# A graph network on one core: blocks of 128 nodes in place of 125, and the tile counts that go with them

## The chip, the cores and the metric

The kernel runs on one core of a Trainium2 chip. The metric is the time of one execution on the device in microseconds (us), from the first to the last instruction with what lies around it; lower is better. Engines are named as the profile names them: PE (TensorE matmul), PEld (TensorE weight load), DVE (VectorE), ACT (ScalarE), POOL (GpSimd), SP (SyncE, which here only issues DMAs).

## The reference, cut to what matters

The graph has 12,500 nodes with 64 features and 212,500 edges, sorted by their destination. The reference is, with layernorm(.) over the features:

```
h  = relu(layernorm(x))
agg = segment_sum(h[src] + edge_attr, dst)              # aggregation 0, GIN layer
h  = batchnorm(relu(agg @ W1 + b1) @ W2 + b2)
x1 = x + h
h  = relu(layernorm(x1))
deg = segment_sum(1, dst) incl. one more self loop ; dis = deg ** -0.5
h  = relu(segment_sum((h @ W11)[src] * dis[src]*dis[dst], dst) + b11)   # aggregation 1, GCN layer
h  = relu(segment_sum((h @ W12)[src] * dis[src]*dis[dst], dst) + b12)   # aggregation 2, GCN layer
out = x1 + (h - mean(h)) / sqrt(var(h) + eps) * ln_w + ln_b             # mean, var over all
```

So there are three passes that each add, for every node, rows of its neighbours. The edges are drawn at random and are the same in all three.

## The kernel before, in words

**Blocks and tiles.** Nodes are cut into 100 blocks of PN = 125. A block is a column block j of the node table (nodes on the partitions, X[p, j, :]) and, as destination, a tile (or window) of 125 nodes.

**The dense part.** For the first 58 (pass 0) or 69 (passes 1 and 2) tiles of destinations (DENSE) the sum over neighbours is done as a product with a matrix of edge counts: one tile needs 100 matmuls, one for each block of sources, with 125 x 125 counts in fp8 as weights and a moving operand of 193 (passes 0, 1) or 192 (pass 2) columns, which hold a node's 64 features in three bf16 pieces and in passes 0 and 1 a column of ones (line 1123). They accumulate in one PSUM bank; DVE folds the three pieces (1007), PE turns the result (1216) and DVE adds it to the accumulator `acc` (1031).

**Building the counts.** The counts of a tile are built once, in 25 runs of SUB = 5 destination nodes (NSUB): for each run DVE makes a 128 x 300 one-hot of the sources' blocks (964), ACT a 128 x 125 indicator of their places within a block (1224), and PE multiplies them (1100). Two runs share a PSUM bank, the last one of the 25 has its own; there are two banks. ACT packs a pair's result into fp8 counts (1237, 125 x 500, the odd run 125 x 300) and stores a finished tile to DRAM (1243). Pass 0 builds its 58 tiles; pass 1 builds 13 (11 new ones, and the last two of pass 0 again) and loads the other 56; pass 2 loads all 69, 1.6 MB each (1333).

**The sparse part.** The edges come in 166 groups of 1280 and a rest of 20. What lies beyond the dense tiles is gathered: POOL issues ten indirect DMAs for a group (1310), each of 128 rows of the node table, and PE multiplies them with a selection matrix (1147). Pass 0 has 71 groups and the rest to gather, passes 1 and 2 have 53 and the rest. Four groups' worth of buffers (NSLOT) let POOL run ahead: the gathers of a group wait for PE's matmuls of the group four before. The edge features of all 167 groups are added in pass 0 by the matmuls of line 1140.

**The order** on each engine is written out ahead by `make_plan`, which gives each piece of work a due time in units of an application slot: NAP = 25 slots for a tile, AP_STEP = 4 matmuls of line 1123 in each, runs and groups spread evenly between them.

**Around the passes.** Before pass 0: layernorm in four quarters of 25 blocks (for two of them ACT works tile by tile, lines 789 and 826, for the others DVE), the search for each run's edges (14 columns of 128 runs, by halves of 8 and 6), and their keys (lines 641 to 702). Between pass 0 and 1: batch norm, x1, layernorm and the node table again. Each transfer with nodes on its partitions goes in two pieces (`bands`): partitions 0 to 111, and 112 to 124.

## Time and profile before

| | us |
|---|---|
| median of 3 runs | 4215.72 (4210.96 to 4217.71) |
| the profiled execution | 4205.96 |
| its span | 4204.6 |

| engine | busy, share of the span | what it does most |
|---|---|---|
| PE | 2959.2 (70%) | 19,600 matmuls of line 1123 |
| PEld | 2738.8 (65%) | their weights |
| POOL | 1838.3 (44%) | 1,776 indirect DMAs |
| DVE | 1532.0 (36%) | one-hots, selections, pieces of the edge features |
| ACT | 1343.9 (32%) | indicators and packing of the counts |

The stages, from the first instruction: preparation to about 130 us, pass 0 to 1685, the work between to 1790, pass 1 to 3010, pass 2 and the end to 4204.6. The busy time of PE counts a matmul from its start to a modelled end, and consecutive matmuls overlap, so 70% is not 70% of what PE could do. In the chain of waits the word "issue" is time in which an engine waited for nothing that the profile shows, and "another core or an unknown queue" a wait whose releaser it does not know (there is no other core here).

### The profile page before, as it was taken

What the parts mean: (1) busy time and instruction counts of PE and PEld (TensorE: products, weight loads), DVE (VectorE), ACT (ScalarE), POOL (GpSimd) and SP (SyncE); (2) the same over time, 40 slices, a digit from 0 to 9 for tenths busy, and PEclk for the clock granted to TensorE, in tenths of its full rate; (3) what the DMA queues carried; (4) which work ended last, traced back from release to release, by engine and by line L of the source; (5) the groups of instructions that cost most, each with busy time, mean ns of one, the idle gap of its engine ahead of it and who ended that gap; (6) DMA issues with size and microseconds to landing.
All of it is one profiled execution on the core that took longest, in us unless ns stands there. A gap on an engine that the chain in (4) does not pass through costs nothing.

```text
span 4204.6 us, 67333 instructions
## 1 busy us (share of the span) xinstructions
PE 2959.2 (70%) x26318; PEld 2738.8 (65%) x26318; DVE 1532.0 (36%) x3805; ACT 1343.9 (32%) x3271; POOL 1838.3 (44%) x1833
## 2 busy tenths in 40 slices
PE   1477787777777778457767777777857777777777
PEld 0366776666666667446667767766756666666667
DVE  9466665566565666511122222221101111111112
ACT  6465665566565665531112212221000000000001
POOL 6555444445444452144443444434244444444441
PEclk9788888889888899678887788877877878777888
DMA  4344444434344444423333333333633333333334
GB/s 118 85 124 121 121 123 119 117 120 125 109 120 115 120 136 136 138 98 122 120 108 105 128 125 107 121 104 120 191 115 117 120 118 118 118 123 114 131 118 130
DMA packets 336527, 506.63 MB, mean 120 GB/s; under 512 B 276302, under 2 KB 279620, under 8 KB 310365
## 3 DMA queue, kind: packets, MB, share of 16 engines
q1 hardware_dynamic: 263564, 287.98, 21.7%
q0 software_dynamic: 57952, 89.89, 9.6%
q10 hardware_dynamic: 14690, 124.33, 7.7%
q8 instruction: 219, 3.59, 0.4%
q14 instruction: 102, 0.84, 0.1%
HBM read 364.94 MB, written 137.13 MB: 119 GB/s over the span
## 4 chain that ended last, share of the span: by engine, by line
PE 57%; another core or an unknown queue 18%; issue 11%; ACT 8%; DVE 5%; DMA 0%; DVEq 0%; SPq 0%; ACTq 0%; POOL 0%; POOLq 0%
PE psum L1123 38%; PE psum L1100 7%; ACT arena L1237 4%; PE psum L1147 4%; PE psum L1140 3%; ACT arena L1224 2%; PE psum L1076 1%; DVE arena L964 1%; PE psum L1216 1%; PE psum L1163 1%; PE psum L1160 1%; PE psum L1212 0%; DVE arena L990 0%; ACT arena L826 0%
## 5 line engine op out<-in xcount | busy, mean ns | idle before, releaser
L1310 POOL DMA_INDIRECT arena<-table,srcT x1770 | 1760.2, 994 | 2120.9 <-PE psum L1147 1518.2
L1123 PE MATMUL psum<-arena 125*125 125x193 bf16 (+1 forms) x19600 | 2367.4, 270 | 340.1 <-issue 305.8
L1123 PEld LDWEIGHTS psum<-arena 125*125 125x125 fp8e4 x19600 | 2164.5, 154 | 426.3 <-issue 387.0
L1237 ACT ACTIVATE arena<-psum 125x500 uint16<-125x500 f32 (+1 forms) x923 | 661.8, 717 | 1277.0 <-PE psum L1100 678.9
L1100 PE MATMUL psum<-arena 128*125 128x300 f16 x1775 | 577.1, 327 | 465.3 <-ACT arena L1237 205.7
L964 DVE TENSOR_SCALAR arena<-iota,keyT,oddT 128x300 f16<-128x300 f16 x1775 | 582.9, 356 | 253.5 <-PE psum L1100 137.4
L1100 PEld LDWEIGHTS psum<-arena 128*125 128x125 fp8e4 x1775 | 266.1, 150 | 552.5 <-issue 306.9
L1224 ACT ACTIVATE arena<-iota,modT 128x125 uint8<-128x125 f16 x1775 | 600.7, 389 | 13.2 <-DVE arena L1060 9.2
L1292 ACT ACTIVATE cneg<-cst 125x1 f32<-125x1 f32 x25 | 5.1, 203 | 1146.6 <-DVE arena L1051 996.6
L974 DVE SCALAR_TENSOR_TENSOR arena<-relT,psum 128x960 bf16<-128x960 f16 x272 | 310.1, 1140 | 0.0
L997 DVE TENSOR_REDUCE arena<-psum 96x65 f32<-96x195 f32 (+1 forms) x275 | 97.5, 354 | 518.0 <-PE psum L1147 375.0
L1007 DVE TENSOR_REDUCE arena<-psum 125x64 f32<-125x192 f32 x196 | 68.6, 350 | 575.4 <-PE psum L1123 287.8
L990 DVE TENSOR_TENSOR arena<-arena 128x650 f32<-128x650 f32 x334 | 274.1, 821 | 3.2 <-issue 2.5
L1140 PE MATMUL psum<-arena 128*96 128x195 bf16 x1662 | 203.1, 274 | 0.1
L1216 PE MATMUL psum<-ident,arena 125*64 125x125 f32 x196 | 61.8, 315 | 183.2 <-DVE arena L1007 107.9
L1006 DVE COPY cnt<-psum 125x1 f32<-125x1 f32 x127 | 19.7, 155 | 464.7 <-remote 277.8
L1147 PE MATMUL psum<-arena 128*96 128x192 bf16 x1776 | 187.6, 255 | 0.6 <-ACT arena L1224 0.6
L1031 DVE SCALAR_TENSOR_TENSOR acc<-psum,acc 64x125 f32<-64x125 f32 x196 | 54.6, 278 | 349.6 <-remote 192.5
L1140 PEld LDWEIGHTS psum<-arena 128*96 128x96 bf16 x1662 | 180.7, 137 | 1.2 <-issue 0.3
L1147 PEld LDWEIGHTS psum<-arena 128*96 128x96 bf16 x1776 | 166.7, 130 | 1.0 <-issue 0.7
L1026 DVE SCALAR_TENSOR_TENSOR acc<-psum,acc 65x96 f32 (+1 forms) x275 | 68.9, 251 | 254.6 <-PE psum L1212 163.3
L1216 PEld LDWEIGHTS psum<-ident,arena 125*64 125x64 f32 x196 | 24.0, 123 | 200.3 <-DVE arena L1007 116.6
(222 smaller groups left out, 996.1 us busy)
## 6 DMA issues: line engine op xcount, KB each, us to landing
arena<-counts SPq DMA_DIRECT2D x125, 1600.0 KB
counts<-arena ACTq DMA_DIRECT2D x71, 1600.0 KB
arena<-in_edge_attr_dram SPq DMA_DIRECT2D x166, 320.0 KB
arena<-table,srcT POOLq DMA_INDIRECT x1770
table<-arena SPq DMA_DIRECT2D x8, 1050.0 KB
table<-arena ACTq DMA_DIRECT2D x25, 168.0 KB
arena<-table SPq DMA_DIRECT2D x4, 1050.0 KB
arena<-in_x_dram ACTq DMA_DIRECT2D x4, 700.0 KB
```

The lines of the kernel that those rows point to most:

```text
L964: dve.tensor_scalar(oh(v % NOH), iota1[:, :], keyT[:, v:v + 1], oddT[:, v:v + 1], ALU.is_equal, ALU.mult).then_inc(v_oh, 1)
L974: dve.scalar_tensor_tensor(out=S, in0=rel, scalar=0.0, in1=it, op0=ALU.add, op1=ALU.is_equal).then_inc(v_S, 1)
L990: dve.tensor_tensor(ebuf(e, i + 1)[0:parts, 0:nt * FE], a, upper, ALU.subtract).then_inc(v_rest1 if i == 0 else v_rest2, 1)
L997: dve.tensor_reduce(qbuf(n % 2)[:, 0:fe], ps_q.rearrange("p (s f) -> p f s", s=3)[:, 0:fe, :], X, ALU.add).then_inc(v_fq, 1)
L1100: pe.matmul(to, ob(v % NOB).bitcast(FP8), oh(v % NOH), start=(side == 0), stop=(side == 1 or i == NSUB - 1), skip_group_check=True).then_i ...
L1123: last = pe.matmul(ps_v[n % 2][0:PN, 0:xc], A(slot)[0:PN, j, 0:PN], X[0:PN, j, 0:xc], start=(at == 0), stop=(at == J - 1))
L1140: last = pe.matmul(ps_q, S[0:parts, t, :], e3(v % NEDGE)[0:parts, t, :, :], start=(t == 0), stop=(t == nt - 1 and not gathered))
L1147: last = pe.matmul(to, S[0:parts, t, :], gbuf(slot)[0:parts, t, :].rearrange("p (s f) -> p s f", s=3), start=(k > 0 and t == 0), stop=(t = ...
L1216: pe.transpose(ps_v[m % 2][0:F, 0:PN], vbuf(m % 2)[0:PN, :], ident[0:PN, 0:PN]).then_inc(p_win, 1)
L1224: act.activation(ob(v % NOB), iota1[:, 0:PN], ACT.Abs_reciprocal_sqrt, bias=modT[:, v:v + 1], scale=STEP).then_inc(a_ob, 1)
L1237: act.activation(A2(slot)[0:PN, :, i // 2 * NWORD:i // 2 * NWORD + n_w], ps_b[at % NBANK][0:PN, 0:n_w * J].rearrange("p (x j) -> p j x", j=J),
L1310: pool.indirect_dma_start(out=gbuf(slot)[0:parts, t, :], out_offset=None, in_=tables[k], in_offset=bass.IndirectOffsetOnAxis(ap=idx, axis= ...
```

## The change

A block has 128 nodes (98 blocks, of which the last has 84 real ones; the table has 12,544 rows, the last 44 empty). A tile has 26 runs of 5 nodes, the last run cut to 3, so all runs come in pairs. The dense part has 56, 68 and 68 tiles, 7168 and 8704 nodes in place of 7250 and 8625. The groups to gather follow: 72 and the rest in pass 0, 52 and the rest in passes 1 and 2. The quarters have 28, 28, 21 and 21 blocks. Every transfer goes in one piece. The batch and graph norms and the loops over four blocks (25 as before) treat their last, shorter piece apart. The 70 tiles that are built make 1820 columns of keys instead of 1775, 15 columns of 128 instead of 14.

```diff
-PN = 125
+PN = 128
-NSUB = 25
+NSUB = 26
-DENSE = (58, 69, 69)
+DENSE = (56, 68, 68)
+CUTS = (0, 28, 56, 77, 98)
...
-    QG = [(PN * d * (E // N) - MARGIN) // (P * NT) for d in DENSE]
+    QG = [(PN * d * (E // NV) - MARGIN) // (P * NT) for d in DENSE]
-    NEV = (NSUB + 1) // 2
+    NEV = NSUB // 2
...
-            return (0, PN // 16 * 16), (PN // 16 * 16, PN)
-        NBAND = 2
+            return ((0, PN),)
+        NBAND = 1
...
-        chunk = [(c * JC, (c + 1) * JC) for c in range(NCH)]
+        chunk = [(CUTS[c], CUTS[c + 1]) for c in range(NCH)]
...
-            pl["s0"] = D1 % NA if k == 2 else 0
+            pl["s0"] = first_slot[k]
...
-                    for at in range(i * AP_STEP, (i + 1) * AP_STEP):
-                        j = at
-                        if k == 1 and q == 0 and j % JC == 0:
-                            pe.wait_ge(v_lo, NCH + j // JC + 1)
+                    for at in range(i * AP_STEP, min((i + 1) * AP_STEP, J)):
+                        j = order2[at] if k == 2 and q == 0 else at
+                        if k == 1 and q == 0 and j in CUTS:
+                            pe.wait_ge(v_lo, NCH + chunk_of[j] + 1)
...
-                    n_w, at = NWORD if i % 2 else 3, b // NSUB * NEV + i // 2
+                    at = b // NSUB * NEV + i // 2
+                    n_w = min(NWORD, WORDS - i // 2 * NWORD)
```

In preparation a few small operations are added that turn a node into its tile and run (four on one row of 13, one more on the runs):

```diff
             V(dve.tensor_copy(node, run_first))
+            V(dve.tensor_scalar(tile_f, node, 1.0 / PN, 0.5 / PN - 0.5, ALU.mult, ALU.add))
+            V(dve.tensor_scalar(tile_f, tile_f, MAGIC, None, ALU.add))
+            V(dve.tensor_scalar(tile_f, tile_f, MAGIC, None, ALU.subtract))
+            V(dve.scalar_tensor_tensor(out=node, in0=tile_f, scalar=-float(PN), in1=node, op0=ALU.mult, op1=ALU.add))
...
+            V(dve.scalar_tensor_tensor(out=node, in0=tile_f, scalar=float(NSUB), in1=node, op0=ALU.mult, op1=ALU.add))
```

How the order on the engines changes. PE in pass 0, the end of an early tile, before (1123 tile matmuls, 1100 builds, 1212 turning a group, 1140 edge features):

```order
L1123 MATMUL psum<-arena 125x193 x4
L1100 MATMUL psum<-arena 125x300
L1123 MATMUL psum<-arena 125x193 x4
L1100 MATMUL psum<-arena 125x300
L1212 MATMUL psum<-ident,arena 65x96
L1123 MATMUL psum<-arena 125x193 x4
L1100 MATMUL psum<-arena 125x300
L1123 MATMUL psum<-arena 125x193 x4
L1216 MATMUL psum<-ident,arena 64x125
```

The same place now (1151 tile matmuls, 1130 builds, 1246 turning a tile):

```order
L1130 MATMUL psum<-arena 128x294
L1151 MATMUL psum<-arena 128x193 x2
L1130 MATMUL psum<-arena 128x294
L1151 MATMUL psum<-arena 128x193 x4
L1130 MATMUL psum<-arena 128x294
L1242 MATMUL psum<-ident,arena 65x96
L1151 MATMUL psum<-arena 128x193 x4
L1130 MATMUL psum<-arena 128x294
L1151 MATMUL psum<-arena 128x193 x4
```

The last slot of a tile has two matmuls instead of four, and a tile has one build more, six columns narrower. ACT in pass 0 at the end of a tile, before (1224 indicator, 1237 packing, 1243 store of the tile):

```order
L1224 ACTIVATE arena<-iota,modT 128x125 x2
L1237 ACTIVATE arena<-psum 125x100x5
L1224 ACTIVATE arena<-iota,modT 128x125
L1237 ACTIVATE arena<-psum 125x100x3
L1224 ACTIVATE arena<-iota,modT 128x125 x2
L1237 ACTIVATE arena<-psum 125x100x5
L1243 DMA counts<-arena 128x3200
```

Now (1254 indicator, 1268 packing, 1274 store):

```order
L1254 ACTIVATE arena<-iota,modT 128x128 x2
L1268 ACTIVATE arena<-psum 128x98x4
L1254 ACTIVATE arena<-iota,modT 128x128 x2
L1268 ACTIVATE arena<-psum 128x98x5
L1254 ACTIVATE arena<-iota,modT 128x128
L1274 DMA counts<-arena 128x3136
```

The short packing of the lone 25th run is gone: a tile has 13 pairs, the last of them with four words instead of five. PE in pass 2, where nothing is built, before:

```order
L1147 MATMUL psum<-arena 96x3x64 x10
L1123 MATMUL psum<-arena 125x192 x16
L1212 MATMUL psum<-ident,arena 64x96
L1123 MATMUL psum<-arena 125x192 x16
L1216 MATMUL psum<-ident,arena 64x125
L1123 MATMUL psum<-arena 125x192 x12
L1076 MATMUL psum<-w12b,acc 125x64 x4
L1123 MATMUL psum<-arena 125x192 x76
```

And now (1175 gathered group, 1151 tile matmuls):

```order
L1175 MATMUL psum<-arena 96x3x64 x10
L1151 MATMUL psum<-arena 128x192 x20
L1242 MATMUL psum<-ident,arena 64x96
L1151 MATMUL psum<-arena 128x192 x74
L1246 MATMUL psum<-ident,arena 64x128
L1151 MATMUL psum<-arena 128x192 x12
L1105 MATMUL psum<-w12b,acc 128x64 x4
```

Nothing changes its place there; 98 matmuls go by for a tile instead of 100.

## Rows read from the trace of the kernel before

**Rows 1.** Groups of instructions: line, count | busy, mean ns | idle before, releaser.

```profile
L1123 PE MATMUL psum<-arena 125*125 125x193 bf16 (+1 forms) x19600 | 2367.4, 270 | 340.1 <-issue 305.8
...
L1310 POOL DMA_INDIRECT arena<-table,srcT x1770 | 1760.2, 994 | 2120.9 <-PE psum L1147 1518.2
```

**Rows 2.** Busy us (count) of PE, PEld, DVE, ACT, POOL; clock, DMA share, GB/s.

```profile
130.00:1685.00 1555.00, 1151.62 (x9921) 1047.47 (x9922) 961.48 (x2438) 924.06 (x2320) 737.42 (x694) 0.86 0.42 121
...
1790.00:3010.00 1220.00, 889.69 (x8064) 841.98 (x8065) 255.95 (x763) 255.40 (x576) 497.40 (x520) 0.82 0.36 119
3010.00:4188.00 1178.00, 850.42 (x7787) 792.47 (x7786) 146.33 (x367) 22.66 (x79) 501.87 (x532) 0.80 0.38 121
```

**Rows 3.** Timeline of part of pass 2: start, us, what [idle before].

```profile
3603.25 0.94 POOL L1310 DMA_INDIRECT arena<-table,srcT  x1 [11.43 <-PE psum L1147]
...
3610.30 0.62 PE L1123 MATMUL psum<-arena 125*125 125x192 bf16 x5 [0.46 <-issue]
...
3614.47 0.94 POOL L1310 DMA_INDIRECT arena<-table,srcT  x1 [0.30 <-issue]
...
3617.41 4.52 PE L1123 MATMUL psum<-arena 125*125 125x192 bf16 x30 [1.08 <-issue]
```

**Rows 4.** Busy time in two stretches without table work, columns as in rows 2.

```profile
1795.00:1832.00 37.00, 5.07 (x18) 2.63 (x16) 0.00 (x0) 1.13 (x3) 22.65 (x24) 0.50 0.16 34
3081.00:3100.00 19.00, 19.00 (x225) 19.00 (x225) 2.34 (x5) 0.00 (x0) 0.00 (x0) 0.97 0.53 192
```

**Rows 5.** Chain of waits, shares by line: pass 0, pass 1, pass 2.

```profile
by line: PE psum L1123 23.7%; PE psum L1100 16.0%; another core or an unknown queue 15.6%; PE psum L1140 9.4%; ACT arena L1237 9.3%; issue 7.1%; ACT arena L1224 4.3%; PE psum L1147 4.0%; DVE arena L964 1.8%; PE psum L1160 1.5%; PE psum L116
...
by line: PE psum L1123 43.8%; another core or an unknown queue 26.3%; issue 11.6%; PE psum L1100 4.6%; PE psum L1147 3.6%; ACT arena L1237 2.1%; PE psum L1076 2.0%; ACT arena L1224 1.2%; PE psum L1191 1.1%; DVE arena L964 1.0%; PE psum L121
...
by line: PE psum L1123 60.2%; issue 18.2%; another core or an unknown queue 12.0%; PE psum L1147 4.1%; PE psum L1076 2.6%; PE psum L1216 1.2%; PE psum L1212 0.4%; DVEq L1026 0.4%; DVE arena L1007 0.4%; DVE acc L1031 0.2%; DVE acc L1026 0.1%
```

**Rows 6.** Chain of waits, pieces in which PE streams: start, us, what.

```profile
1655.07 0.13 PE psum L1100
...
1665.77 1.71 PE psum L1123 x20
1667.48 0.92 PE psum L1140 x10
1668.40 0.83 PE psum L1147 x10
...
1843.53 7.83 PE psum L1123 x92
...
3088.43 8.25 PE psum L1123 x100
```

**Rows 7.** Line 1100 on PE, pass 0 and pass 1, columns as rows 1.

```profile
L1100 PE MATMUL psum<-arena 128*125 128x300 f16 x1434 | 462.1, 323 | 364.4 <-ACT arena L1237 205.7 <-issue 109.0 <-DVE arena L964 46.0
...
L1100 PE MATMUL psum<-arena 128*125 128x300 f16 x325 | 109.3, 336 | 86.1 <-ACT arena L1224 47.9 <-issue 29.3 <-DVE arena L964 8.3
```

**Rows 8.** ACT in pass 0, columns as in rows 1.

```profile
L1237 ACT ACTIVATE arena<-psum 125x500 uint16<-125x500 f32 x690 | 500.7, 726 | 596.9 <-PE psum L1100 305.4 <-remote 273.6 <-issue 16.2
L1224 ACT ACTIVATE arena<-iota,modT 128x125 uint8<-128x125 f16 x1432 | 485.6, 389 | 0.0
```

**Rows 9.** Who waited for whom in pass 2: us, times, longest.

```profile
POOL arena L1310 <- PE psum L1147: 458.1, 50, 30.2
```

**Rows 10.** Weight loads of two lines: ns min/median/max, first and last start.

```profile
L1123 PEld LDWEIGHTS psum<-arena x19600: 132/137/233, 171.6 to 4180.5; 125*125 125x125 fp8e4 x198
...
L618 PEld LDWEIGHTS psum<-arena x182: 102/104/119, 7.7 to 17.9; 128*128 128x128 bf16 x182
```

**Rows 11.** Chain of waits in the preparation.

```profile
41.44 8.39 ACT arena L826 x25
...
92.97 0.88 DVE arena L686
...
103.54 0.97 DVE arena L702
```

308 lines of the change are left out of this document (171 added, 137 removed).

## The prediction, made before the change was run

> **What bounds the kernel now.** I read the groups of instructions first, then the busy time by stage, the timeline of one cycle of pass 2, and the chain of waits. The groups show PE with 19,600 tile matmuls as the largest item, and POOL idle for 2120.9 us, 1518.2 of them waiting for PE's gathered matmuls: POOL follows PE, not the other way round [rows 1]; in pass 2 too it waits 458.1 us for PE, once for each of 50 groups [rows 9]. By stage PE is busy 70 to 74%, ACT 59% in pass 0 and hardly at all in pass 2, and the DMA engines are at 0.36 to 0.42 [rows 2]. No engine is full, so the timeline has to tell where PE loses a quarter of its time.
>
> It shows a cycle. POOL starts ten gathers at 3603.25, the last at 3614.47. PE streams on for six more microseconds, and from about 3609.3 gets a few matmuls at a time with nothing to wait for ("issue"), until 3617.41, when it streams again [rows 3]. This is 8 us in which some 14 pairs go by. It is not data that is missing, and not bandwidth: in 37 us of pass 1 with nothing but gathers, PE started 18 matmuls at a DMA share of 0.16 and 34 GB/s, while in 19 us of pass 2 without a gather it was busy for all 19, with 225 matmuls at a DMA share of 0.53 [rows 4]. So what slows PE goes with POOL's bursts of gathers; I don't know the mechanism. The chain of waits gives the price: "issue" and "unknown queue" are 22.7% of pass 0, 37.9% of pass 1 and 30.2% of pass 2 [rows 5], which by the lengths of the stretches (1555, 1220 and 1103 us) is 353, 462 and 333 us, or 4.9, 8.6 and 6.7 us for one of the 72, 54 and 50 groups in them. The rest of the chain is nearly all PE itself, but for ACT and line 964 in pass 0 (9.3 + 4.3 + 1.8 = 15.4%).
>
> My model is therefore: time = PE's streaming work + a fixed loss for each gathered group. The change works on the first, and barely on the second.
>
> **Term 1, tile matmuls.** They go from 58 x 100 + 69 x 100 + 69 x 100 = 19,600 to 56 x 98 + 68 x 98 + 68 x 98 = 18,816: 312 less in pass 0, 236 less in each of the others. Where PE streams, one costs 1.71 / 20 = 85.5 ns in pass 0, 7.83 / 92 = 85.1 in pass 1, 8.25 / 100 = 82.5 in pass 2 [rows 6]. Rows and columns of the weights don't enter there: 192 columns at 2.4 GHz are 80 ns, so the moving operand sets the spacing, and it keeps its width. That gives -26.7, -20.1 and -19.5 us. The mean granted clock of 0.80 to 0.86 [rows 2] says that a part runs at 1.2 GHz and costs twice as much, but that part sits behind the bursts (30 matmuls in 4.52 us right after one [rows 3]), whose number stays, so I keep the price at 2.4 GHz. In pass 0 some of the gain meets ACT: by its 15.4% against the 60% of PE's lines I take a fifth off, -21.4. Together -61.0 us; the bounds are -40 (pass 0 gains nothing) and -108 (each of the 784 at its whole share of busy and idle time, (2367.4 + 340.1) / 19,600 = 138 ns [rows 1]).
>
> **Term 2, builds.** Pass 0 has 1456 instead of 1450, pass 1 14 x 26 = 364 instead of 325. A build that PE streams costs 0.13 us [rows 6]; at its mean busy time it is 0.323 or 0.336 [rows 7]. 45 x 0.13 = +5.9 us; if all 39 of pass 1 stand at 0.336 and its idle time of 86.1 / 325 us comes along, it is +24. All 1820 are six columns of 300 narrower, by the same row 2.6 ns each, -4.6 us. Net +1.3. The one-hots of DVE and the indicators of ACT grow by the same six in pass 0, 6 x 0.389 = 2 us of ACT; its packings go from 58 x 13 = 754 to 56 x 13 = 728, by the row of the long form -26 x 0.726 = -19 us, less what the short ones among them were cheaper [rows 8]. So ACT, too, has less to do in pass 0 and does not become later than PE. What it hides is lost if ACT paced pass 0; that is the second rival.
>
> **Term 3, gathered groups.** One more in pass 0: 4.9 + ten matmuls of line 1147 at 0.83 [rows 6] = +5.7. One less in pass 1 (8.6 + 0.8) and in pass 2 (6.7 + 0.8): -9.4 and -7.5. Net -11.2 us; the bounds are 0 and -17.
>
> **Term 4, the ends.** Preparation: two quarters of ACT's work by tiles have 21 in place of 25, -8 x 8.39 / 25 = -2.7 us on the chain; the second half of the key work goes from 6 to 7 columns of runs, a sixth of the 11.5 us between 92.97 and 104.5, +1.9; a few operations on a row of 13 are added, +0.8 [rows 11]. Nothing in sum. The stretch between passes 0 and 1 (105 us) and the norms at the end work on 98 blocks instead of 100: -2; four tile ends less (turning, folding): -2. The transfers in one piece spare issues on SP and ACT, none of which PE waits for in the passes; 0, and at best -5. Counts are loaded 122 times instead of 125 and are 2% smaller, beside a DMA share of 0.4: 0.
>
> **Sum.** -61.0 + 1.3 - 11.2 - 4 = -74.9. From the profiled execution, 4205.96 us (span 4204.6 and 1.4 around it), this gives 4131. The median of the three runs, 4215.72, lies 9.8 above the profiled one, and the time I forecast is such a median: **4141 us**.
>
> **Weight loads.** With 128 columns the weights take another form. The loads of line 1123, 125 columns in fp8, last 137 ns; the only line with 128 x 128 weights beside streaming PE, 618, has 104 ns [rows 10]. Both are longer than what a pair costs (82.5 ns), so loads already overlap with matmuls, and I count nothing for it: at most 33 ns at each of some hundred restarts behind a wait, -5 us. The Trainium skill (TensorE: Matmul & The Clock Gate, Weight-path perf modes — Fast Weight Load (FWL) and DoubleRow) says that the fast load is on when there are exactly 128 weight columns and the type isn't fp32, which the two rows bear out; its section LDWEIGHTS (loading the stationary operand) says that a load costs its columns at 1.2 GHz, hence 2.5 ns more for three more columns. By the second alone, and with loads on the path, 18,816 x 2.5 ns would be 47 us lost; by the first there is nothing to lose and nothing to win as long as the moving columns set the pace.
>
> **Rival 1, PE is paced by the number of its instructions.** The three passes have very different matmuls and yet the same time for each: 1555 / 9921 = 157, 1220 / 8064 = 151, 1178 / 7787 = 151 ns [rows 2]. If this is a rate at which PE is fed, some 750 fewer matmuls (784 - 45, ten gathered, the ends) are worth 750 x 155 = 116 us: 4100 us. Against it speaks the stretch of 225 matmuls in 19 us, 84 ns each, while nothing was gathered [rows 4].
>
> **Rival 2, small gain.** ACT and DVE pace pass 0 (the waits of line 1100 for ACT are 205.7 us there [rows 7]) and the 39 builds of pass 1 stand at their busy time: 21.4 + 39 x 0.2 = 29 us of the sum are gone: 4170 us. Against: in half of those waits ACT itself had waited for PE first, 305.4 us [rows 8].
>
> **Rival 3, slower.** Wide weight loads cost the moving operand something. The stream of line 1140 pays 9 ns a matmul more than 1147 for three more columns (0.92 against 0.83 for ten [rows 6]), so a spacing can exceed its columns. At 9 ns on each of 18,816 it is +169: 4310 us. It decides from 74.9 / 18,816 = 4 ns on. Nothing in the trace has a wide load beside a long moving operand; that the spacing of 1123 is within 3 ns of its columns with loads of 137 ns speaks against.
>
> **Rival 4, nothing gained.** A burst starts when PE ends a gathered group. If the loss lasts as much longer as PE has fewer matmuls in its cycle, that is if gathers set the pace after all, the 178 cycles give the gain back at 0.42 us each: 4216 us. Against: POOL's wait for PE in every one of the 50 cycles [rows 9].
>
> **How the numbers follow.** The forecast has 0.54, rival 1 0.16, rival 2 0.16, rival 3 0.07, rival 4 0.07. What a measurement of this kernel can tell from no change is about 0.2%, 8 us. The first three are faster; rival 4 is the same or, half the time, a little off it to one side. This gives faster 0.86, same 0.06, slower 0.08. The range takes in the forecast with its bounds (the best ends of the terms together, -108 + 1.3 - 17 - 9 = -133; the worst, -40 + 19 = -21), rivals 1 and 2, and leaves rival 3 and the half of rival 4 out: 4085 to 4190 us.
>
> **What the profile after would show.** Term 1: streaming pieces of 98 tile matmuls at 82 to 86 ns, and a busy time of PE lower by about 3 to 4% in pass 2. Term 3: losses of 8 us behind each burst, as long as before, 53 in pass 2. Rival 1: time per PE matmul stays at 151 to 157 ns in every pass; under my model it rises slightly. Rival 2: pass 0 as long as before, with ACT's share of the chain above 15%. Rival 3: the spacing in the stream above 87 ns. Weight loads: the median for the tile matmuls falls from 137 ns to about 104 [rows 10] without any of it in the time; if the time falls with it, by far more than 75 us, my reading that loads are hidden is wrong.

## The result, and the profile after

| | before | after |
|---|---|---|
| median | 4213.34 us (10 runs, nine from 4202.41 to 4227.82) | 4174.45 us (10 runs, 4162.47 to 4194.19) |
| profiled execution | 4205.96 us | 4186.14 us |

The ratio is 0.9916 with a 95% interval of 0.9894 to 0.9937: 0.84% faster, 35 us by the ratio and 39 by the medians, where 74.9 were forecast. One of the ten runs of the kernel before fell in a slow state, with 9146.66 us, and is not in the ratio. The sign is right and the time lies in the range, but only about half of the gain is there. When both kernels were run again beside the experiments below, in other sets of runs, the kernel before took 4289 to 4300 us and the changed one 4233, ratio 0.9863 (0.9836 to 0.9891), 59 us. Experiments are therefore given as ratios to the kernel before of their own set.

The first view is the windows of the three passes, from the first build or tile matmul to the last tile matmul, first of before, then of after. Columns are those of [rows 2]: busy time (count) of PE, PEld, DVE, ACT and POOL; clock, DMA share, GB/s.

```profile
112.50:1681.00 1568.50, 1155.66 (x9939) 1050.90 (x9940) 968.51 (x2448) 930.72 (x2340) 750.84 (x707) 0.86 0.41 119
1763.90:3010.90 1247.00, 911.27 (x8258) 862.09 (x8259) 256.11 (x764) 263.93 (x591) 508.79 (x532) 0.82 0.37 121
3015.80:4180.60 1164.80, 844.25 (x7747) 787.61 (x7746) 142.04 (x348) 20.17 (x74) 501.87 (x532) 0.80 0.38 121
```

```profile
114.50:1716.30 1601.80, 1139.99 (x9641) 954.95 (x9642) 972.68 (x2448) 906.24 (x2318) 741.38 (x717) 0.84 0.40 115
1794.30:3022.80 1228.50, 898.03 (x8042) 802.12 (x8042) 265.85 (x797) 279.92 (x643) 497.51 (x522) 0.81 0.36 120
3027.00:4161.90 1134.90, 828.79 (x7496) 733.69 (x7494) 140.01 (x343) 20.07 (x74) 492.35 (x522) 0.79 0.37 122
```

Set beside the terms of the forecast, summed by pass:

| us | forecast | measured |
|---|---|---|
| pass 0 | -21.4 + 0.8 - 3.7 + 5.7 = -18.6 | +33.3 |
| pass 1 | -20.1 + 5.1 - 0.9 - 9.4 = -25.3 | -18.5 |
| pass 2 | -19.5 - 7.5 = -27.0 | -29.9 |
| the rest | -4 | -4.7 |
| sum | -74.9 | -19.8 |

(The two profiled executions are 19.8 us apart, about half as far as the medians, 39: a profile is one execution.) Passes 1 and 2 came out near the forecast; pass 0 got longer, though PE has 15.7 us less to do in it and ACT 24.5. So PE's idle time there grew, from 1568.5 - 1155.7 = 412.8 to 461.8 us. The group of the builds in pass 0 shows where; it answers to the first line of [rows 7]:

```profile
L1130 PE MATMUL psum<-arena 128*128 128x294 f16 x1438 | 447.8, 317 | 421.8 <-ACT arena L1268 197.6 <-issue 175.1 <-DVE arena L991 45.6
```

The waits that name ACT and DVE are about as they were (205.7 and 46.0 before), but "issue", the sign of the starved stretches, went from 109.0 to 175.1. One wait has to be taken out of this comparison. The first forty gathers come in a row, from 108.0 to 159 us in the changed kernel, and PE stands still once in and behind them, which the chain of waits shows as

```profile
137.33 25.21 issue
```

while the kernel before has 17.8 us at that place, and there the profile put PE's wait down to ACT (line 1237). Without this wait "issue" grew from 109 to 150 us and the waits for ACT from 188 to 198. The chain of waits says the same; these are the shares by line of passes 0 and 1 of after, against [rows 5]:

```profile
by line: PE psum L1151 22.1%; another core or an unknown queue 16.9%; PE psum L1130 14.9%; issue 10.0%; PE psum L1168 8.6%; ACT arena L1268 6.9%; PE psum L1175 4.2%; ACT arena L1254 3.4%; DVE arena L991 3.0%; PE psum L1188 1.8%; PE psum L11
by line: PE psum L1151 38.0%; another core or an unknown queue 32.7%; issue 9.7%; PE psum L1130 4.4%; PE psum L1175 3.0%; ACT arena L1268 2.7%; ACT arena L1254 2.1%; PE psum L1105 1.8%; PE psum L1221 1.0%; PE psum L1202 1.0%; PE psum L1246 
```

In pass 0 "issue" and "unknown queue" are 26.9% in place of 22.7%, while ACT and DVE's line together fell from 15.4 to 13.3%. A burst looks as before. This is the timeline of one in pass 2, to be held beside [rows 3]: ten gathers from 3108.62 on, PE streaming for five more us, then 2.58 and 5.22 us without a matmul.

```profile
3108.62 0.94 POOL L1344 DMA_INDIRECT arena<-table,srcT  x1 [27.41 <-PE psum L1175]
...
3109.93 3.63 PE L1151 MATMUL psum<-arena 128*128 128x192 bf16 x42
...
3116.13 0.30 PE L1246 MATMUL psum<-ident,arena 128*64 128x128 f32 x1 [2.58 <-issue]
...
3119.86 0.94 POOL L1344 DMA_INDIRECT arena<-table,srcT  x1 [0.30 <-issue]
...
3122.84 0.28 DVE L1058 SCALAR_TENSOR_TENSOR acc<-psum,acc 64x128 f32<-64x128 f32 x1 [6.77 <-remote]
...
3123.18 1.97 PE L1105 MATMUL psum<-w12b,acc 65*128 65x64 f32 x8 [5.22 <-DVE acc L1058]
```

The last two lines show how such a stretch hides. PE is said to wait for DVE; but DVE's addition needs the transpose that ended at 3116.43, and begins 6.4 us later, its releaser not known ("remote"). So a burst also holds up what one engine hands to another. In pass 0 builds are handed from DVE and ACT to PE and back all the time. The waits of that pass, before and after (engine and line, for whom: us, times, longest):

```profile
ACT arena L1237 <- remote: 288.0, 69, 17.1
PE psum L1100 <- issue: 117.4, 61, 7.0
DVE arena L964 <- remote: 79.2, 54, 4.6
```

```profile
ACT arena L1268 <- remote: 361.8, 97, 6.7
PE psum L1130 <- issue: 187.7, 76, 25.2
DVE arena L991 <- remote: 150.5, 96, 4.0
```

All three grew by 70 to 74 us. They overlap, so they don't add up, but this is where pass 0 lost its time. The profiles of the later runs say the same. Over the three profiles of the kernel before with its bursts (one of them with two blocks left out of every tile) and the five of the changed kernel (one each with transfers in two pieces, 125 weight columns and 58 tiles), the sums for pass 0 are:

| pass 0, us | before | changed |
|---|---|---|
| PE idle in all | 413 to 433 | 462 to 500 |
| PE's builds, "issue" | 114 to 117 | 144 to 188 |
| ACT's packing, "remote" | 288 to 370 | 362 to 447 |
| DVE's one-hots, "remote" | 79 to 92 | 151 to 208 |

(The ranges of ACT's row overlap, but within each set of runs this sum, too, grew. DVE's about doubled.)

Weights of the tile matmuls now load as foreseen; against 132/137/233 in [rows 10]:

```profile
L1151 PEld LDWEIGHTS psum<-arena x18816: 95/98/310, 171.8 to 4161.8; 128*128 128x128 fp8e4 x199
```

### The profile page after: what moved, and what is told of

Read it like the earlier page. It is cut to its first block, busy times and chain, and to the rows that moved or that the text cites. A ratio compares the mean times of both kernels' runs of the same rounds, so it can differ in the third digit from the quotient of the medians.

```text
span 4184.8 us, 65813 instructions
## 1 busy us (share of the span) xinstructions
PE 2905.5 (69%) x25565; PEld 2519.0 (60%) x25565; DVE 1547.6 (37%) x3844; ACT 1329.4 (32%) x3277; POOL 1809.8 (43%) x1825
## 4 chain that ended last, share of the span: by engine, by line
PE 54%; another core or an unknown queue 19%; issue 13%; ACT 7%; DVE 6%; DMA 1%; DVEq 0%; ACTq 0%; POOL 0%; SPq 0%; POOLq 0%
PE psum L1151 36%; PE psum L1130 7%; PE psum L1175 4%; ACT arena L1268 3%; PE psum L1168 3%; ACT arena L1254 2%; DVE arena L991 1%; PE psum L1105 1%; PE psum L1188 1%; PE psum L1246 1%; PE psum L1242 1%; PE psum L1192 1%; DVE arena L1017 0%; DVE arena L1001 0%
## 5 line engine op out<-in xcount | busy, mean ns | idle before, releaser
L1151 PE MATMUL psum<-arena 128*128 128x193 bf16 (+1 forms) x18816 | 2313.0, 273 | 341.1 <-issue 310.1
L1151 PEld LDWEIGHTS psum<-arena 128*128 128x128 fp8e4 x18816 | 1878.2, 109 | 564.3 <-issue 426.4
L1268 ACT ACTIVATE arena<-psum 128x490 uint16<-128x490 f32 (+1 forms) x910 | 631.1, 694 | 1313.7 <-remote 708.0
L1130 PE MATMUL psum<-arena 128*128 128x294 f16 x1820 | 572.7, 320 | 551.1 <-issue 232.7
L991 DVE TENSOR_SCALAR arena<-iota,keyT,oddT 128x294 f16<-128x294 f16 x1820 | 604.6, 357 | 379.3 <-remote 197.6
L1254 ACT ACTIVATE arena<-iota,modT 128x128 uint8<-128x128 f16 x1820 | 616.8, 389 | 10.0 <-DVE arena L1089 7.5
L1130 PEld LDWEIGHTS psum<-arena 128*128 128x128 fp8e4 x1820 | 192.7, 106 | 660.5 <-issue 402.9
L1034 DVE TENSOR_REDUCE arena<-psum 128x64 f32<-128x192 f32 x192 | 67.2, 350 | 510.0 <-PE psum L1151 255.8
L1175 PE MATMUL psum<-arena 128*96 128x192 bf16 (+1 forms) x1766 | 190.9, 257 | 1.6 <-issue 1.6
L1168 PEld LDWEIGHTS psum<-arena 128*96 128x96 bf16 x1662 | 184.8, 140 | 2.4 <-issue 0.7
L1033 DVE COPY cnt<-psum 128x1 f32<-128x1 f32 x124 | 19.2, 155 | 423.5 <-remote 245.3
L1175 PEld LDWEIGHTS psum<-arena 128*96 128x96 bf16 (+1 forms) x1766 | 169.5, 130 | 2.0 <-issue 1.8
```

The lines of the kernel that those rows point to most:

```text
L991: dve.tensor_scalar(oh(v % NOH), iota1[:, :], keyT[:, v:v + 1], oddT[:, v:v + 1], ALU.is_equal, ALU.mult).then_inc(v_oh, 1)
L1130: pe.matmul(to, ob(v % NOB).bitcast(FP8), oh(v % NOH), start=(side == 0), stop=(side == 1 or i == NSUB - 1), skip_group_check=True).then_i ...
L1151: last = pe.matmul(ps_v[n % 2][0:PN, 0:xc], A(slot)[0:PN, j, 0:PN], X[0:PN, j, 0:xc], start=(at == 0), stop=(at == J - 1))
L1168: last = pe.matmul(ps_q, S[0:parts, t, :], e3(v % NEDGE)[0:parts, t, :, :], start=(t == 0), stop=(t == nt - 1 and not gathered))
L1175: last = pe.matmul(to, S[0:parts, t, :], gbuf(slot)[0:parts, t, :].rearrange("p (s f) -> p s f", s=3), start=(k > 0 and t == 0), stop=(t = ...
L1254: act.activation(ob(v % NOB), iota1[:, 0:PN], ACT.Abs_reciprocal_sqrt, bias=modT[:, v:v + 1], scale=STEP).then_inc(a_ob, 1)
```

## The experiments

### First four: transfers, weight loads, the split, the tile matmuls

Two pieces again:

```diff
-            return ((0, PN),)
+            return (0, 112), (112, PN)
...
-        NBAND = 1
+        NBAND = 2
```

> The changed kernel with each table, x and node transfer in two pieces again (partitions 0 to 111 and 112 to 127). The forecast missed in pass 0: its stretch grew by some 33 us in the profile where 18 less was expected. Theory L (one-piece transfers are late: a transfer of 128 partitions in one piece is slower in landing or queues behind others in the preparation and between the passes): this run is 10 us or more faster than the changed kernel's 4174. Theory B (the pace of pass 0 is that of its builds and gather bursts, transfers take no part): 4174, within 8 us. If the two issues cost what they did in the forecast: at most 5 us slower.

Measured: 4228.21 us, ratio 0.985 (0.9816 to 0.9885), against 0.9863 for the changed kernel itself. No difference can be measured, but the two intervals leave room for 20 us either way, so theory L's 10 us are not excluded by this run. That one-piece transfers are by themselves what pass 0 lost is excluded further down: they stay in the runs without bursts, and there the pass gains its full share.

125 weight columns in tile matmuls:

```diff
-                        last = pe.matmul(ps_v[n % 2][0:PN, 0:xc], A(slot)[0:PN, j, 0:PN], X[0:PN, j, 0:xc],
+                        m = PN if at == 0 else 125
+                        last = pe.matmul(ps_v[n % 2][0:m, 0:xc], A(slot)[0:PN, j, 0:m], X[0:PN, j, 0:xc],
```

> The changed kernel whose tile matmuls after a tile's first load only 125 of the 128 weight columns, so that the last three rows of each tile miss most of their sum; the check of the counts is set to pass. Everything else stays: 98 blocks, 26 runs, 56/68/68 tiles. The weight loads should last 137 ns again instead of 98. Theory H (weight loads are hidden behind 82 ns of moving columns, as forecast): 4174 within 8 us, spacing in the stream unchanged. Theory W (the wide load gave part of the gain by shorter loads at restarts and behind bursts): slower by 10 to 60 us, above all in passes 1 and 2. Theory W2 (the wide load costs pass 0 its gain): faster by 20 us or more, in pass 0.

Measured: 4225.54, ratio 0.984 (0.9802 to 0.9877). The line of the weight loads of this run:

```profile
L1152 PEld LDWEIGHTS psum<-arena x18816: 95/137/234, 173.4 to 4202.5; 128*125 128x125 fp8e4 x196, 128*128 128x128 fp8e4 x3
```

The loads are back at 137 ns, pass 2 takes 1139.8 us in place of 1136.0, and the whole is no slower (8 us faster, within 20). Loads of 98 or 137 ns beside matmuls that follow each other every 82 ns make no difference that can be measured: theory W falls for all but its smallest values, theory H fits best, and W2's 20 us are at the edge of the intervals. The Trainium skill (TensorE: Matmul & The Clock Gate, Weight-path perf modes — Fast Weight Load (FWL) and DoubleRow) ties the fast load to exactly 128 weight columns of a type other than fp32; by that rule, 125 against 128 columns alone should switch it, and the trace agrees with 137 against 98 ns for fp8. For fp32 it agrees in the matmuls of line 1076 (now 1105), whose loads take 189 ns with 125 and 192 with 128 columns, and not in the transposes of the last section.

58 tiles in pass 0:

```diff
-DENSE = (56, 68, 68)
+DENSE = (58, 68, 68)
```

> The changed kernel with 58 tiles in pass 0 in place of 56 (58, 68, 68): two tiles, 52 builds and 196 tile matmuls more in pass 0, three gathered groups fewer there, passes 1 and 2 as they are but for two tiles fewer to build (the kept ones stay 70). Theory P (PE's stream and a fixed loss for each burst, as forecast): 196 x 0.0855 + 52 x 0.13 = +23.5, three bursts and their matmuls less -17: +6, 4180. Theory A (ScalarE paces pass 0 between the bursts at 0.39 + 0.36 = 0.75 us for a build, and tile matmuls are free there): 52 x 0.75 = +39, -17: +22, 4196. Theory G (the bursts cost pass 0 more than I read, about 8 us each as in pass 1): +23.5 - 27 = -3 or less: 4170. The profile tells pass 0's length beside 1602.

Measured: ratio 0.9864 (0.9829 to 0.9899), the same as with 56; pass 0 is 1645.7 us against 1644.7. Theories P and G are both within the interval; A's +22 is just outside. Two tiles more and three gathered groups fewer cancel out.

Two blocks left out of every tile, in the kernel before:

```diff
-                    for at in range(i * AP_STEP, (i + 1) * AP_STEP):
+                    for at in range(i * AP_STEP, min((i + 1) * AP_STEP, J - 2)):
...
-                                         start=(at == 0), stop=(at == J - 1))
+                                         start=(at == 0), stop=(at == J - 3))
```

> The kernel before, leaving out the last two blocks of every tile's matmuls (98 in place of 100; the sums miss these blocks, the check of the counts is set to pass). 116 + 138 + 138 = 392 tile matmuls fewer, nothing else changes: term 1 alone, at half its size. Theory P: -392 x 0.0845 = -33 us (-10 in pass 0, -11.5 in each of the others): 4180. Theory A (tile matmuls are free in pass 0): -23 us, 0 in pass 0: 4190. Theory G (gathers set the pace everywhere, matmuls are free): 0, 4213. If PE is paced by its number of instructions: 392 x 0.155 = -61: 4152.

Measured: 4257.28, ratio 0.9936 (0.9899 to 0.9973), -27 us (-12 to -43). Theory P's -33 and A's -23 both fit; that tile matmuls are free everywhere (0) or that each costs 155 ns (-61) is excluded. So a tile matmul has about the price that the forecast gave it.

### Both kernels again, and both without the bursts of pass 0

> The kernel before once more, with a profile beside the other runs of this call. The four runs just made stood beside a kernel before of 4295 us in place of 4213, and their passes 1 and 2 were as long as in the first profile of the changed kernel, pass 0 18 to 30 us longer. Theory S (pass 0 alone is what differs from one set of runs to the next): pass 0 about 1620 to 1640 where the whole is near 4290, passes 1 and 2 within 5 us of 1247 and 1165. Otherwise all three passes are longer by some 2%.

> The changed kernel once more, unchanged. If the variants' ratio of 0.984 to 0.986 came from their edits, this gives 0.9916 again. Theory S (the set of runs decides, not the edits): 0.984 to 0.987, that is 60 to 65 us of the 75 forecast, and pass 0 shorter than that of the kernel before in the same call by 5 to 20 us.

Measured: 4290.29 (0.9986, 0.996 to 1.0013) and 4233.18 (0.9863). The kernel before is longer in all three passes of this set: 1629.7, 1266.0 and 1187.3 us, so theory S is wrong as put. The changed one has

```profile
114.50:1759.20 1644.70, 1144.75 (x9642) 961.42 (x9642) 972.22 (x2448) 906.31 (x2318) 735.54 (x717) 0.81 0.40 112
1837.30:3075.20 1237.90, 895.74 (x8042) 796.72 (x8042) 265.69 (x797) 279.99 (x643) 498.35 (x522) 0.80 0.36 119
3080.30:4216.30 1136.00, 811.64 (x7495) 724.16 (x7493) 139.84 (x342) 20.07 (x74) 492.36 (x522) 0.81 0.38 121
```

This is +15.0, -28.1 and -51.3 in its passes, where pass 0 was expected 5 to 20 us shorter than its twin's. How much passes 1 and 2 gain differs between sets, but both times pass 0 gains nothing.

One gather in ten is issued in pass 0, and the ten matmuls of a group all read that one, so the sums of these groups are wrong:

```diff
...
-                                             gbuf(slot)[0:parts, t, :].rearrange("p (s f) -> p s f", s=3),
+                                             gbuf(slot)[0:parts, t if k > 0 else 0, :].rearrange("p (s f) -> p s f", s=3),
...
-            for t in range(nt):
+            for t in range(nt if k > 0 else 1):
                 idx = srcT[:, t, g - G0:g - G0 + 1] if g < G else src_l[0:R, t:t + 1]
```

> The kernel before with one in ten of the gathers of pass 0: each gathered group there fetches its first tile of 128 edges alone and its ten matmuls all read that one, so the sums of those groups are wrong; every other instruction of every engine stays, and passes 1 and 2 too. The 72 bursts of 11 us in pass 0 become single gathers. Forecast's model: their fixed loss goes, 72 x 4.9 = 353 us, pass 0 from 1568 to about 1215. Theory A (ScalarE paces the builds at 0.75 us): 1450 x 0.75 = 1088 plus the stretch before the first tiles: 1090 to 1150, so the gathers cost more than the chain shows. If gathers cost nothing in pass 0: 1568.

> The changed kernel with the same edit. Set against the kernel before with the edit, passes 1 and 2 being shorter by 48 us in both cases. Forecast's model (tile matmuls set pass 0 where it is not starved): pass 0 shorter than its twin by 27 + 0.8 - 0.8, about 21 to 27 us. Theory A (builds set it): equal within 6 us (1456 against 1450 builds, 4.5 us). Theory F (the 26th build or the fuller packing costs something by itself, 30 to 50 us): longer than its twin by 20 us or more. Theory G (what pass 0 lost lies in the bursts): shorter by 15 to 30 us.

Measured: 3729.92 (0.8688) and 3591.79 (0.838). The windows of pass 0, of the kernel before and then the changed one:

```profile
112.60:1167.40 1054.80, 1002.59 (x9939) 939.22 (x9940) 935.96 (x2448) 910.79 (x2340) 64.39 (x68) 0.99 0.48 148
114.50:1124.40 1009.90, 969.13 (x9641) 845.48 (x9642) 928.51 (x2448) 887.02 (x2318) 68.94 (x69) 1.00 0.49 150
```

Both theories had the kernel before too long here (1215, and 1090 to 1150): the bursts of pass 0 cost more than either said. Now the change shortens the pass by 44.9 us, more than theory G's 15 to 30. So the builds, the 26th among them, and ACT's packings are not what went wrong (A and F fall): what pass 0 lost lies in the bursts. By difference they cost 1629.7 - 1054.8 = 574.9 us before, 8.0 for each of 72 groups, and 1644.7 - 1009.9 = 634.8 after, 8.7 for each of 73. Passes 1 and 2, whose bursts stayed, are 45 and 48 us shorter in the changed kernel of this pair.

### No bursts at all, and bursts spread

The same edit for all passes (`range(1)` in place of `range(nt)`), in both kernels:

> The changed kernel with one in ten of the gathers in every pass (the gathered groups read their first tile of edges ten times; their sums are wrong). Pass 0 went from 1645 to 1010 us by this, 8.7 us a group. The forecast took a fixed loss of 8.6 and 6.7 us a group in passes 1 and 2. By that: pass 1 from 1238 to 780 to 800, pass 2 from 1136 to 780 to 800. If PE streams all the rest (6664 x 0.083 + ten gathered matmuls a group at 0.084 + turns): pass 2 near 620, which puts a burst at 10 us.

> The kernel before with the same edit. The difference between the two without bursts is the change's worth by PE's stream alone: forecast -45 in pass 0 as already seen, -20 in pass 1 + 39 x 0.13 = -15, -20 in pass 2, the ends -8: 85 to 95 us in all. Theory G (bursts take part of it back, in pass 0 alone): the twin's passes 1 and 2 differ by 15 to 20 each. If bursts give something there (one fewer, 9 us each, forecast): with them -28 and -51 were seen in this set of runs, so 10 to 30 us less without.

Measured: 2582.24 and 2670.07. **Without bursts the change is worth 87.8 us**, as the stream model has it. The windows of the passes, of the kernel before and then the changed one:

```profile
112.50:1165.70 1053.20, 1001.01 (x9939) 937.47 (x9940) 936.21 (x2448) 910.53 (x2340) 64.39 (x68) 1.00 0.48 148
1248.30:1979.30 731.00, 730.30 (x8258) 729.07 (x8259) 254.10 (x765) 264.14 (x591) 51.36 (x54) 1.00 0.49 175
1984.00:2642.60 658.60, 650.72 (x7746) 649.29 (x7746) 142.28 (x347) 20.18 (x74) 50.88 (x54) 0.99 0.52 179
```

```profile
114.50:1124.60 1010.10, 969.14 (x9642) 845.53 (x9642) 928.21 (x2448) 886.94 (x2318) 68.55 (x69) 1.00 0.49 150
1202.40:1915.60 713.20, 712.70 (x8041) 699.13 (x8042) 262.49 (x797) 280.13 (x643) 50.81 (x53) 1.00 0.48 174
1920.80:2558.20 637.40, 631.77 (x7496) 628.72 (x7493) 140.09 (x343) 20.08 (x74) 50.10 (x53) 0.99 0.50 180
```

PE is busy for practically the whole of passes 1 and 2, at a granted clock of 0.99 to 1.00. Its busy time falls by 31.9, 17.6 and 19.0 between the two kernels: terms 1 and 2 at full size. Against the kernel before of the same sets with its bursts,

```profile
112.50:1742.20 1629.70, 1196.68 (x9939) 1088.99 (x9940) 968.76 (x2448) 931.21 (x2340) 752.80 (x707) 0.84 0.40 115
1824.80:3090.80 1266.00, 913.80 (x8258) 864.71 (x8259) 256.38 (x765) 264.20 (x591) 510.81 (x532) 0.81 0.37 119
3095.40:4282.70 1187.30, 855.54 (x7747) 794.70 (x7746) 142.14 (x348) 20.16 (x74) 503.15 (x532) 0.79 0.38 119
```

the price of a group is 576.5 / 72 = 8.0, 535.0 / 54 = 9.9 and 528.7 / 54 = 9.8 us (the changed kernel: 8.7, 9.9, 9.4 for 73, 53 and 53), not 4.9, 8.6 and 6.7. A good third of it goes with the clock: the same matmuls are busy for 2966.0 us with bursts and 2382.0 without, 584 of the 1640 us. With bursts PE stands idle for 27 to 28% of each pass, and the mean granted clock falls to 0.79 to 0.84, between the levels of 1.2 GHz (0.5) and 2.4 GHz (1.0). What the lower level costs is seen right behind a burst: the 30 matmuls of [rows 3] that start at 3617.41 took 4.52 us, 151 ns each, at a mean granted clock of 0.56, against 82.5 ns where PE streams in that pass [rows 6].

Then the gathers were spread, in both kernels. PE counts every fourth tile matmul, and gather t of a group waits for t tenths of the way between two gathered groups:

```diff
+                if i >= NSLOT and nt == NT and t > 0:
+                    a, b = (at_tick[k, pl["gats"][m]] for m in (i - NSLOT, i - NSLOT + 1))
+                    pool.wait_ge(p_tick, a + (b - a) * t // NT)
                 idx = srcT[:, t, g - G0:g - G0 + 1] if g < G else src_l[0:R, t:t + 1]
```

> The changed kernel with the ten gathers of a group spread: gather t waits until PE has done t tenths of the tile matmuls between two gathered groups, by a new count of every fourth tile matmul. Same gathers, same matmuls, the result is the reference's. Theory K (PE has a stock of some 120 instructions at the start of a burst, is fed badly while gathers follow each other at 1.25 us and until 3 us after, and a pause between two gathers lets it be fed): the 8 us go, the passes shorten towards those without bursts, 3000 to 3600 us in all. Theory R (each gather takes its share of the feed, 0.75 us a piece, however they lie): 4233, within 30. Worse if the pauses make gathered groups late: 4300 or more.

> The changed kernel with one pause in each burst: the sixth gather waits until PE has done half of the tile matmuls between two gathered groups; the result is the reference's. Theory K: a burst of five lasts 5.6 us, with 3 us behind it against a stock of about 5.5 us: 3 us lost twice, 6.2 in place of 8.5 a group, 176 groups: -400 us at best, 3830; with trickling feed less, 3900 to 4100. Theory R: 4233, within 30.

 (the same with `t == 5` in place of `t > 0`)

Measured: **3324.33 us, ratio 0.7752** (0.7713 to 0.7792), and 3631.45 (0.8472). Nothing is left out in either. Theory R falls: how the gathers lie decides, and 909 us lie between 4233 and 3324. Theory K has 3324 in its range, but had put the run with a single pause at 3830 at best, 200 us too high. The clock of the whole span rises from 0.807 to 0.924.

> The kernel before with its gathers spread as in the changed kernel's run with the same edit (3324 us, 0.775 of the kernel before). Theory G (the change is worth 88 us where no burst takes part, and the bursts take 30 to 50 of them back): 3324 + 80 to 95 = 3405 to 3420, ratio 0.792 to 0.797. If what was lost in pass 0 has another cause than bursts: 3324 + 35 to 60 = 3360 to 3385.

Measured: 3372.19 (0.7855, 0.7826 to 0.7884). The change is worth 48 us here. That is below what theory G expected (80 to 95) and inside what was written down for another cause than bursts (35 to 60). By passes it is 20.4, 19.2 and 10.2 us. But the edit has not ended the starving: PE still stands idle for 241, 155 and 175 us in the passes of the changed kernel (1292.4 - 1051.2 = 241.2 in pass 0), where it is 41, 0.5 and 6 without bursts, and its gathers still follow each other in close order (0.30 us from the end of one to the next), mostly in threes and fours in passes 1 and 2, up to 15 in pass 0. So this run tells neither for nor against theory G.

### The price of a burst, rows or time, and another split

```diff
-DENSE = (56, 68, 68)
+DENSE = (56, 76, 76)
```

> The changed kernel with 76 dense tiles in passes 1 and 2 in place of 68 (56, 76, 76), its gathers in bursts as they are. It tests the price of a burst: 8 tiles are 784 tile matmuls x 0.0845 = +66 us in each pass, 8 x 26 builds more in pass 1 (x 0.13 = +27), and 13 or 14 gathered groups fewer in each. With the prices found without bursts (9.9 and 9.4 us a group, ten matmuls 0.83 each included there): pass 1 -135 + 93 = -42, pass 2 -127 + 66 = -61, -103 in all: 4130 in this set of runs, ratio 0.96. With the forecast's prices (8.6 + 0.8, 6.7 + 0.8): -34 - 35 = -69: 4165. If gathered groups cost only their matmuls: +130, 4360.

Measured: 4117.87, ratio 0.9593 (0.9551 to 0.9635), 115 us below the changed kernel where 103 were worked out (the two intervals give about 20 us either way). The measured price of a group holds when groups are exchanged for tiles; the forecast's would have given 69.

Half the rows of each gather (the gathered matmuls then read 64 partitions, so these sums are wrong):

```diff
-                    out=gbuf(slot)[0:parts, t, :], out_offset=None, in_=tables[k],
+                    out=gbuf(slot)[0:min(parts, 64), t, :], out_offset=None, in_=tables[k],
```

> The changed kernel, each gather fetching 64 rows in place of 128 (the other half of each tile of edges is left out, and the gathered matmuls read 64 partitions, so those sums are wrong): the same number of gathers, half the rows and bytes. If the loss of a burst goes with its length in time and a gather takes as long (0.94 us, one each 1.25): 4233 within 30, passes 1 and 2 as before. If it goes with the rows or bytes that are moved: half of the loss goes, 0.5 x (635 + 525 + 499) = -830: about 3400. If the gathers get shorter with their rows, the trace shows it at line 1344, and the loss goes with the length of the burst + 3 - 5.5 us.

Measured: 4317.16 (1.0049, 1.0024 to 1.0075), slower than with all rows. The line of the gathers, and pass 2 by its windows:

```profile
L1344 POOL DMA_INDIRECT arena<-table,srcT x1760 | 1661.2, 944 | 2338.5 <-PE psum L1175 1745.2 <-issue 552.3 <-DMA table<-arena 25.6
```

```profile
3083.00:4255.00 1172.00, 817.29 (x7439) 717.54 (x7438) 143.02 (x355) 21.61 (x75) 470.97 (x522) 0.80 0.33 109
```

The DMA share fell to 0.33, a gather takes 944 ns on average in place of 980, and the loss stayed. So it does not go with rows and bytes; together with the spread gathers above this leaves the gather instructions themselves, in close order. Why the run became 84 us slower instead of equal is open.

The two steps together, spread gathers and 76 tiles:

> The changed kernel with spread gathers and 76 tiles in passes 1 and 2. With gathers spread a group costs (914 - 713) / 53 = 3.8 and (892 - 637) / 53 = 4.8 us beside its matmuls and POOL's gathers are nearly back to back, so more tiles should pay little: pass 1 -14 x 4.9 + 93 = +24, pass 2 -14 x 5.9 + 66 = -17: +7, 3331. If the loss falls faster than the number of gathers (longer pauses between them): 3200 to 3300.

Measured: **3100.77 us, ratio 0.7234** (0.7215 to 0.7254), against 0.7752 with 68 tiles. Both estimates were too high, +7 (3331) and the 3200 to 3300 for a loss that falls faster than the number of gathers. It is the best kernel of this study, 28% below the kernel before and 27% below the changed one (4233), and it leaves nothing out. Its timeline in pass 2 shows what a spread burst looks like:

```profile
2601.97 0.95 POOL L1349 DMA_INDIRECT arena<-table,srcT  x1 [0.30 <-issue]
2603.82 0.95 POOL L1349 DMA_INDIRECT arena<-table,srcT  x1 [0.91 <-PE psum L1151]
2605.07 0.95 POOL L1349 DMA_INDIRECT arena<-table,srcT  x1 [0.30 <-issue]
...
2606.00 1.01 PE L1177 MATMUL psum<-arena 128*96 128x192 bf16 x10
...
2606.85 1.48 PE L1151 MATMUL psum<-arena 128*128 128x192 bf16 x16
...
2607.29 0.95 POOL L1349 DMA_INDIRECT arena<-table,srcT  x1 [1.27 <-PE psum L1177]
```

Pauses of 0.9 to 1.3 us between gathers in place of 0.30, after one or two of them, are enough: PE's lines follow each other, and none has a wait in brackets. Behind the first four groups all gathers of passes 1 and 2 come singly or in pairs here, but for a few threes, and PE is idle for 44 and 42 us. In pass 0 the same edit leaves up to 15 in close order, and PE idle for 249.

> The kernel before with spread gathers and 77 tiles in passes 1 and 2 (40 gathered groups in each), beside the changed kernel with spread gathers and 76 tiles (39 groups), which took 3101 us and has next to no starved stretch in passes 1 and 2. In the pair with 69 and 68 tiles the spread gathers left the change 48 us of its 88, and about as many starved stretches in one as in the other. Theory G (wherever PE is not starved the change brings its full worth by the stream): passes 1 and 2 shorter by 18 to 25 each between the twins, pass 0 by 20 to 43 as far as it is starved, 3101 + 75 to 100 = 3175 to 3200, ratio 0.741 to 0.747. If the missing 40 us have to do with spreading itself: 3140 to 3160.

Measured: 3164.3 (0.7388, 0.7348 to 0.7428), 64 us above its twin. Theory G had 75 to 100, the other one 40 to 60; the time lies between them, and the passes tell more. The windows of the three, of the kernel before and then the changed one:

```profile
118.30:1419.60 1301.30, 1069.51 (x9940) 975.55 (x9940) 961.17 (x2448) 922.20 (x2340) 785.57 (x707) 0.96 0.50 144
1502.60:2372.50 869.90, 824.02 (x9113) 816.71 (x9113) 295.53 (x945) 392.62 (x895) 374.18 (x392) 0.97 0.53 181
2377.70:3135.70 758.00, 716.51 (x8401) 709.71 (x8400) 124.23 (x322) 20.18 (x74) 369.38 (x392) 0.97 0.59 195
```

```profile
117.50:1413.40 1295.90, 1046.99 (x9641) 880.30 (x9642) 959.45 (x2448) 902.02 (x2318) 784.01 (x717) 0.93 0.51 142
1490.80:2334.90 844.10, 800.51 (x8887) 775.18 (x8888) 307.02 (x986) 408.44 (x955) 367.01 (x382) 0.97 0.53 181
2340.30:3075.30 735.00, 692.92 (x8133) 684.63 (x8131) 121.61 (x316) 20.07 (x74) 361.26 (x382) 0.96 0.57 196
```

Passes 1 and 2, in which PE is hardly starved any more, are 25.8 and 23.0 us longer than in the changed kernel. This is the full worth of the change: 252 tile matmuls at 82.5 ns are 21, and one gathered group comes on top. Pass 0, where PE is still starved (idle for 1295.9 - 1047.0 = 248.9 us), is only 5.4 longer.

Fewer and longer pauses (`t in (3, 6)` in place of `t > 0`):

> The changed kernel with 76 tiles in passes 1 and 2 and its ten gathers in runs of three, three and four with two longer pauses, in place of ten with nine short ones (3101 us). Theory K (a stock of some 120 instructions, 5 to 6 us, that fills in a pause): a run of three lasts 3.75 us, within the stock, and a longer pause fills it better: 3000 to 3090, pass 0 below 1296. Theory E (the evener the better, a short pause lets PE be fed at once, and each stretch of back-to-back gathers costs by its length): 3150 to 3300.

Measured: 3304.19 (0.7741, 0.7681 to 0.7801), 203 us slower than with nine short pauses. Theory K, a stock that covers a run of a few gathers, falls in that form: three or four in a row already cost. PE's idle time in passes 1 and 2 is 112 and 73 us in place of 44 and 42. The evener they lie, the better (E).

## Why the forecast missed

- **Term 1, tile matmuls: right.** PE's busy time fell by 68.4 us in the three passes where nothing starves it; the forecast's terms for it are -66.3 (tile matmuls, uncut) + 1.3 (builds) - 0.8 (gathered matmuls) = -65.8. The fifth taken off in pass 0 for ACT was wrong: without bursts pass 0 gained 43 us, 32 in PE's work and 11 in its waits.
- **Term 2, builds: right in size.** Passes 1 and 2 without bursts gained 17.8 and 21.2 us, so the 39 builds of pass 1 stand at 0.1 us each (21 for the same 236 tile matmuls in pass 2, 18 in pass 1).
- **Term 3, gathered groups: the step that failed**, in two ways. The one that made the forecast miss is its constancy. The model was a stream plus a fixed loss for each group, and the forecast kept the loss of the other groups and priced one more in pass 0. The loss in pass 0 went from 8.0 to 8.7 us a group: 0.7 x 73 + 8.0 = 59 us lost there, against 45 gained. (Each figure is from one profile of either kernel. Profiles of pass 0 in one set of runs lie up to 30 us apart, which is 0.4 us a group, so the growth is less sure in its size than in its sign.) The other is its size: 4.9 us a group in pass 0, read from "issue" and "unknown queue" in the chain of waits, where leaving the bursts out gives 8.0 (8.6 and 6.7 against 9.9 and 9.8 in the others). By itself the size would hardly have moved the forecast, as the groups change by one in each pass: +8.8 - 10.7 - 10.6 = -12.5 in place of -11.2. In the profile that the prices were read from, the chain's two entries come to 1148 us; against the run without bursts PE was idle for 1008 us more and busy for 529 us more. The chain gives none of the 529, the part that goes with the clock. I saw the 30 slow matmuls behind a burst and set them aside because the number of bursts stays.
- **Term 4, the ends: right**, -4.7 for -4. Weight loads: right, 98 ns and nothing of it in the time.
- **Rival 1**: excluded, by the run with two blocks left out (-27 where 155 ns a matmul gives -61) and by the passes without bursts, 105, 89 and 85 ns a PE matmul in the changed kernel. The sign named for it, the time for each matmul, is no help: with bursts it is 166, 153 and 151 ns. **Rival 2** had the time (4170) but not the cause: ACT's share of the chain (lines 1268 and 1254) fell, and the 39 builds cost little. **Rival 3**: excluded; this piece of the chain of after gives 82.6 ns a tile matmul, as [rows 6] of before did:

```profile
3096.34 8.09 PE psum L1151 x98
```

- **Rival 4**, that bursts give the gain back, was nearest to what happened; it was priced at 0.42 us a cycle in all passes and is 0.7 in pass 0 alone.
- **The range**: its worst end, 21 us less, is 4195 and not 4190.

Shown is that the missing part goes with the bursts: it is gone without them, in pass 0 (-43 in place of +15), and in passes 1 and 2 the change keeps its full worth where spreading ends the starving. The spread runs don't test pass 0, as they leave it starved; the change gives 20 and 5 us in it there. Shown by the traces is the place: hand-overs to ACT and DVE that arrive late, waits with the releaser "remote", which pass 0 doesn't have at all without bursts. Not settled is why more of them fall into a burst after the change (for ACT 97 in place of 69 in the first set of runs and 110 in place of 95 in the second, for DVE 96 in place of 54 and 113 in place of 63), so that a burst costs 0.7 us more. With 58 tiles the price is the same, 8.6 to 8.7 us: 1645.7 - 1010.1 = 635.6 us, less 24 to 36 for the two tiles, over 70 groups. So the split is not the cause, as far as one profile tells.

Passes 1 and 2 speak against a loss that grows everywhere. By the prices without bursts the change is worth 17.8 + 9.9 and 21.2 + 9.8 us there, 59 in all. Measured with bursts were 48 in the first set of runs, 79 in the second and 93 in the pair whose bursts were left out of pass 0. In pass 2 the difference between the first two lies in PE's busy time, 15 us less in the one and 44 in the other, and so in the clock; why the sets differ isn't settled.

Nor is it shown how gathers starve PE. One simple way can be looked at in the traces. The profile has a DMA queue that it calls "instruction", whose transfers of 16 KB go with PE's work: 219 in the kernel before, 213 in the changed one, 226 in that with 76 tiles. These are its lines, with the number of transfers, MB and share of the DMA engines, of the changed kernel and of the one without bursts:

```profile
q8 instruction: 213, 3.49, 0.3%
q8 instruction: 213, 3.49, 0.6%
```

One such transfer takes 1.0 us by the median in both. So the transfers themselves are no slower between gathers; whether something before or behind them is late, the traces don't show.

## What to carry to other kernels

When one engine waits for nothing that the profile shows, find what another engine does at that time, and price it by leaving that out, not by its share of a chain: leaving out showed a cost of 1640 us (1537 against the first profile) where the chain had shown 1148. Work that is issued in bursts by one engine may starve another; spread it by waits on the progress of the engine that it disturbs, and look in the trace whether it now lies spread. And where engines hand work to each other under such a disturbance, as in pass 0, its price per burst may change with the work between the bursts: a gain counted at a constant price is then not safe.
